# Attention over edges: the exponentials are kept in one place, in SBUF, and VectorE takes them from there

## What was changed

The bank's copy of the exponentials (`a_ps`) is gone. ScalarE computes the exponentials of a group once, into the last eight columns of `VA`, and VectorE's product reads them there, spread over the 16 columns of each head.

```diff
-            a_ps = [ps[7][:, 32 * i:32 * i + 32].rearrange("p (k h) -> p k h", h=HEADS) for i in range(2)]
...
                             dve.wait_ge(a_ready, g + 1)
                             V.tensor_tensor(VA[g % 2][:, :, 0:C].rearrange("p k (h c) -> p k h c", h=HEADS),
                                             kv[:, r, :, C:2 * C].rearrange("p k (h c) -> p k h c", h=HEADS),
-                                            a_ps[g % 2].unsqueeze(3).to_broadcast([LANES, GRP, HEADS, HD]),
+                                            VA[g % 2][:, :, C:VW].unsqueeze(3).to_broadcast([LANES, GRP, HEADS, HD]),
                                             ALU.mult).then_inc(va_ready, 1)
...
                             by_head = score[g % 2][:, :].rearrange("p (k h) -> p k h", h=HEADS)
-                            S.activation(a_ps[g % 2], by_head, ACT.Exp)
                             S.activation(VA[g % 2][:, :, C:VW], by_head, ACT.Exp).then_inc(a_ready, 1)
```

## The computation

```python
Q = (hn @ Wq).reshape(n, H, HD)          # n = 3125, H = 8, HD = 16
K = (hn @ Wk).reshape(n, H, HD)
V = (hn @ Wv).reshape(n, H, HD)
score = jnp.einsum('ehd,ehd->eh', K[src], Q[dst]) / np.sqrt(HD)
score = jnp.clip(score, -5.0, 5.0)
smax = jax.ops.segment_max(score, dst, num_segments=n)
a = jnp.exp(score - smax[dst])
asum = jax.ops.segment_sum(a, dst, num_segments=n)
a = a / asum[dst]
m = V[src] * a[:, :, None]
wV = jax.ops.segment_sum(m, dst, num_segments=n).reshape(n, DIM)
```

## The kernel as it stood

| | |
|---|---|
| median of 3 runs | 1477.88 us (1475.01 to 1479.99) |
| the profiled execution: its own time, its span | 1474.89 us, 1472.3 us |
| granted TensorE clock, mean | 0.786 of full |
| busy in the whole span: TensorE, VectorE, ScalarE, GpSimd | 69%, 59%, 36%, 29% |
| a gather (L1441): least, median, most | 940, 946, 1490 ns |
| VectorE idle before its one-hots (L1481), 660 to 1290 us | 180.4 us in 26 waits, put down to "remote" |
| VectorE idle before the products (L1511), for the gathered rows, 660 to 1290 us | 24.1 us in 22 waits |

### Profiler output for the unedited kernel

How to read it: one execution, slowest core, us unless ns; L and a number is a source line. 1 busy time by engine, 2 the same in 40 slices (tenths; PEclk the granted TensorE clock), 3 DMA queues, 4 the chain that set the end, 5 groups by cost and what they waited for, 6 DMA issues and landing times. The chain is left out here.

```text
span 1472.3 us, 18981 instructions
## 1 busy us (share of the span) xinstructions
PE 1012.8 (69%) x6305; PEld 645.5 (44%) x6305; DVE 867.8 (59%) x2139; ACT 524.1 (36%) x1014; POOL 428.8 (29%) x491
## 2 busy tenths in 40 slices
PE   1399899999999979574465555545454554568895
PEld 1278656455555535353243333333233332345453
DVE  3799757444445656646565666557465665656334
ACT  0389522111111111145353444445344453434001
POOL 3000000000000000016656666656666565610000
PEclk9955599999999989786566666666666566669997
DMA  5000150000000000043222232322323232327100
GB/s 153 13 1 1 37 186 1 8 0 8 1 0 22 22 18 1 17 134 111 86 81 83 86 90 83 93 79 84 89 83 90 76 90 79 88 53 172 26 21 23
DMA packets 49794, 87.84 MB, mean 60 GB/s; under 512 B 12429, under 2 KB 35488, under 8 KB 49459
## 3 DMA queue, kind: packets, MB, share of 16 engines
q0 software_dynamic: 20608, 55.20, 13.0%
q1 hardware_dynamic: 26610, 29.96, 7.5%
q10 hardware_dynamic: 2492, 1.61, 0.4%
HBM read 70.74 MB, written 15.98 MB: 59 GB/s over the span
## 5 line engine op out<-in xcount | busy, mean ns | idle before, releaser
L1441 POOL DMA_INDIRECT counts_all<-kv_d,counts_all x416 | 411.6, 989 | 258.3 <-issue 149.1
L865 PE MATMUL bank<-counts_all,parts 125*128 (+2 forms) x2100 | 411.8, 355 | 28.0 <-DVE parts L1061 9.7
L865 PEld LDWEIGHTS bank<-counts_all,parts 125*128 125x128 f16 x2100 | 191.6, 98 | 232.8 <-issue 19.4
L1581 PE MATMUL bank<-counts_all 125*128 125x128 f16 x1384 | 158.4, 277 | 128.4 <-issue 116.8
L1481 DVE TENSOR_TENSOR parts<-bank,counts_all 128x1012 f16<-128x1012 f32 (+1 forms) x104 | 107.4, 1033 | 194.4 <-remote 180.4
L1581 PEld LDWEIGHTS bank<-counts_all 125*128 125x128 f16 x1384 | 125.6, 127 | 169.6 <-issue 140.0
L1570 PE MATMUL bank<-parts,ident_h 104*128 104x512 f16 x104 | 55.5, 534 | 179.9 <-ACT parts L1635 123.5
L1327 POOL IOTA iota_n<- 128x256 f16 x1 | 0.3, 349 | 560.8 <-POOLq L849 560.8
L1635 ACT ACTIVATE parts<-bank,lane_bias 125x512 f16<-125x512 f32 x173 | 110.9, 681 | 138.4 <-remote 129.9
L1593 PE MATMUL bank<-counts_all,parts 128*128 128x272 f16 x692 | 145.2, 369 | 11.8 <-issue 5.2
L1652 ACT CAST counts_all<-counts_all 128x544 f16<-128x544 f32 x104 | 67.0, 644 | 183.5 <-DVE counts_all L1526 156.4
(11 more groups left out here) (239 smaller groups left out, 1215.6 us busy)
## 6 DMA issues: line engine op xcount, KB each, us to landing
counts_d<-counts_all SPq DMA_DIRECT2D x1, 6835.9 KB
counts_all<-kv_d,counts_all POOLq DMA_INDIRECT x416
counts_all<-counts_d SPq DMA_DIRECT2D x1, 6152.3 KB
kv_d<-counts_all SPq DMA_DIRECT2D x6, 448.0 KB
q_d<-counts_all SPq DMA_DIRECT2D x1, 1562.5 KB
x<-in_x SPq DMA_DIRECT2D x6, 250.0 KB
out<-z SPq DMA_DIRECT2D x6, 250.0 KB
inv_deg<-in_x SPq DMA_DIRECT2D x1, 1400.0 KB
```

Of the source, the lines that this page charges most:

```text
L865: last = T.matmul(agg_ps[p][:, 0:w], pin[:, s, part, :], counts[:, s, bass.ds(b * BLK, w)], start=(s + part == 0), stop=(s + part == NT))
L1441: G.indirect_dma_start(out=out_rows, out_offset=None, in_=table_d, in_offset=bass.IndirectOffsetOnAxis(ap=index, axis=0)).then_inc(signal, 16)
L1581: last = T.matmul(pick_ps[n % DEEP][:, k * C:(k + 1) * C], ohT[n % DEEP][:, w, k, :], Q[:, GTILES[n][w], part, :], start=(w + part == 0), ...
```

## Timing with the edit

New time over old: 1.0041, so close to no change.

The kernel after takes 1482.76 us (median of 25 runs, 1479.31 to 1485.99), the kernel before on the same chips 1476.9 us (25 runs, 1467.63 to 1479.99): a ratio of 1.0041, 95% interval [1.0032, 1.0051], slower by about 5.9 us.

A forecast was written before the change was run, and what follows sets the result against it. GpSimd's gathers were taken as the attention stretch's steady pace. 60% of 15 to 18 us more gather time gave +10 us, less 1 us for the exponential: 1477.9 + 9 = 1487 us, range 1473 to 1498.

The forecast's parts named there:

- GpSimd as the pace of the stage: Attention stretch, some 640 of 1472 us: GpSimd is the steady pace, about 5.1 us for a group's four gathers.
- The exponential is off the path: ScalarE's removed exponential, 0.20 us per group, 20.4 us in all: hardly any of it is on the path.
- the credit of 1 us for it: Removing one exponential per group on ScalarE: 1 to 2 us of gain counted, 1 us subtracted in the sum.
- The prediction's way to the faster side: Broadcast operand doesn't hold gathers up; TensorE starts 0.2 us sooner in a third of groups: about 1471 us; faster 0.15.
- Low part as the one that holds gathers up: VectorE's low part, two operands in SBUF, suspected of lengthening gathers: mean 43 ns over median, 18 us over 416 gathers.
- 15 to 18 us more of gather time: VectorE's product becomes a second operation with two SBUF operands, as long as the low part: GpSimd gets 15 to 18 us.
- 60% of it reaches the end: Share of the added gather time passed on, as VectorE waits for gathers in 22 of about 26 rounds: +10 us.
- +9 us: Whole kernel: +10 us from longer gathers less 1 us for the exponential, 1477.9 + 9 = 1487 us.
- the stalls of some 7 us: About every fourth group VectorE stands still some 7 us behind TensorE, and the gathers fill the ring.

## Review

### Why the prediction was right in direction and mechanism, and where its terms were off

**The main cause.** With the exponentials in SBUF VectorE's product has two operands in SBUF, and an indirect gather of GpSimd that is 0.13 us old while the product runs is held up to the product's end. That happened to 39 of 416 gathers in the kernel after, 12.5 us, and to none before; a gather that began 0.08 us into the product took 1.42 us and not 0.95. All gathers together took 7.8 us more, and the kernel is 5.9 us slower. Their rows arrive later, and VectorE's wait for them went from 24.1 to 50.7 us. The move of the operand alone, with both exponentials kept, made the kernel 1.006 [1.0039, 1.008] as long. In a kernel with a memset of 0.87 us on GpSimd ahead of each group's gathers, which has no stalls of TensorE, the same move lengthened gathers by 31.5 us and the run by 34.0 us (1499.77 against 1465.75 us).

**GpSimd as the pace of the stage: right between the stalls, and only there.** First gather to last, the stage of 642.3 us is 411.6 us of gathers, 121.5 us between them and 109.2 us in which GpSimd waits for a free buffer. That sum alone doesn't show what paces; two runs do. A memset of 0.11 us on GpSimd ahead of each group, 11.6 us in all, cost only about 3.7 us (1.0025 [1.0009, 1.0041]), while in the kernel without stalls longer gathers reached the end one to one.

**The exponential is off the path: right, but the credit of 1 us for it was not there.** It took 20.4 us of ScalarE, and VectorE waited for exponentials only 7.1 us before and 6.2 us after. With the second exponential removed alone (and with it the sums of the exponentials, which that kernel leaves out) it was 1.0024 [1.0009, 1.0039] as long, not shorter. The cause of this small loss stays open. The prediction's way to the faster side goes with it: that a broadcast operand does no harm is refuted by the 39 gathers, and that an exponential less lets ScalarE's one-hots, and so TensorE, start sooner brought no gain.

**Low part as the one that holds gathers up: right.** All 48 lengthened gathers of the kernel before, the first of the stage aside, ended with it, 18.1 us.

**15 to 18 us more of gather time: the term that was oversized.** The product held gathers up for 12.5 us, but the low part, which runs just ahead of it, only for 13.5 us instead of 18.1, since fewer gathers met it. The gathers took 7.8 us more in all. The forecast took the product as a second, independent hit.

**60% of it reaches the end: not worked out, and not a constant.** The prediction took the share from VectorE's waits for gathers, 22 against about 26; but 22 is a count out of 104 groups and 26 that of the stalls, and their ratio gives no share. Measured were 5.9 us for 7.8 us of gather time, about three quarters, if the one pair of traces stands for all executions (within that pair the stage grew by only 1.8 us). With the move alone it was 8.8 us for 8.8 us, in the kernel without stalls one to one, and of the small memset's 11.6 us about a third. The forecast was +9 us and +5.9 us came: gather time was put twice too high and the share passed on somewhat too low, so the two errors cancel in part, and that part is luck.

**What the prediction didn't see.** It took the stalls of some 7 us, in which TensorE's matmuls come one by one and its signals late, as given. They aren't. With another VectorE operation moved to two operands in SBUF (the one-hots), gathers took some 25 us more (48 held up for 30.5 us by it), and the kernel still got 0.9916 [0.989, 0.9942] as long, since idle time before the one-hots fell from 194.4 to 132.0 us (the two traces are of different chips, which explains about 12 us of it). With a memset of 0.87 us of GpSimd ahead of each group there was no stall at all and the kernel took 0.9954 [0.994, 0.9968]; with one of 0.44 us the stalls stayed and it took 1.0075 [1.0053, 1.0097]. So holding gathers up has two effects with opposite signs, the time it takes and the stalls it may prevent. In the change at hand the first won: the product's holds are 0.3 us in the mean, and the idle time before the one-hots only went from 194.4 to 183.4 us.

The granted clock of TensorE is not the cause of any of this. Of the executions of the kernel after, 11 had a mean clock of 0.819 to 0.833 and took 1482.5 us in the median, and 16 had 0.779 to 0.802 and took 1482.9 us. In the kernel with the 0.87 us memset it stood at the lower level (1.2 GHz, 0.5 of full) through nearly the whole stage, 0.746 in the mean of the run against 0.786 before, and that kernel was the faster one.

What makes TensorE's instructions and signals come so late in a stall is not settled. In the stall at 903.5 us VectorE waited for a semaphore that rose 6.8 us after the end of the matmul that raises it; in the kernel without stalls these 6.8 us are 0.01 us in the median. It goes with gathering without a stop: in 19 of the 26 stalls of the kernel before VectorE went on more than 1.5 us after GpSimd's last gather had ended, with the ring full. The loading of code doesn't explain it: 18 loads of 16 KB fall into the stage of the kernel before and 17 into that of the kernel without stalls. No run shows what it is that TensorE and the gathers contend for, if they do.

The Trainium skill, "SBUF — State Buffer", section "Who interferes with whom", says that a VectorE instruction with two SBUF inputs contends with a GpSimd instruction that reads SBUF, and that an instruction with at most one SBUF input, outside the two-port modes, does not. The traces agree with both halves: products with one operand in the bank lengthened no gather, those with two lengthened 39, and VectorE's one-hots turned from harmless to the dearest of all (up to 1.99 us for a gather) when their second operand was moved. The same section reports that a tensor_tensor did not stall a DMA issued from GpSimd, and infers from it that writing descriptors needs another interface. For the indirect gathers of this case that does not hold, and the measurement decides. That it is the reading of the indices from SBUF that waits would fit the 0.13 us, but is not shown; a gather without indices wasn't tried.

### What to carry to other kernels

Look at where both inputs of a VectorE operation lie whenever GpSimd starts indirect gathers beside it: an operand in a bank may be there to leave the gathers alone, and to save a 0.2 us exponential that nothing waits for is no gain against it. Read the price from the least, the median and the most of the gather, and from the timeline where the long ones end. And before a wait is taken as given, find what ends it: here 0.87 us of useless work per group on GpSimd took out stalls that cost more than it did.

### What was not expected of the hardware

- A gather is held up only if the two-operand instruction is running 0.13 us after the gather's start, and then ends 0.81 to 0.84 us after it, in all ten traces; a gather 0.08 us into a product took 1.42 us in two different kernels, and 1.94 us 0.08 us into the 1.21 us one-hots.
- The VectorE instruction itself pays next to nothing for it: 682 against 678 ns for the product, 1035 against 1033 ns for the one-hots.
- 90.1 us of useless work on GpSimd made the kernel 0.5% faster, by taking away all stalls; half the stop per group made it 0.75% slower.
- In a stall a semaphore of TensorE rose 6.8 us after the recorded end of the matmul that raises it. A wait that the profile puts down to "remote" in a program of one core is worth such a look.
